# Latent cross attention: the order of the last round of a turn

**Profile.** The page is one execution under the profiler, slowest core; times in us unless marked ns, Lnnn a source line. Parts: engine busy times, 40 slices in busy tenths (PEclk is TensorE's granted clock), DMA queues, the critical chain, the costliest instruction groups (busy, mean ns, idle before and its releaser), DMA issues. The chain is left out here.

```text
span 3859.9 us, 99037 instructions
## 1 busy us (share of the span) xinstructions
PE 3103.3 (80%) x34558; PEld 2704.9 (70%) x34558; DVE 2558.5 (66%) x7485; ACT 1975.3 (51%) x4178; POOL 641.2 (17%) x768
## 2 busy tenths in 40 slices
PE   3449999999999976666399999999999999653574
PEld 3348888888888864444178888888888888542453
DVE  5558888888888845667477777776777777455000
ACT  1146666666766642333146666666666666321111
POOL 0223233233333310000211111111111111000101
PEclk7669999999999986776589999999999999865787
DMA  2132233232233210000111111111111111212511
GB/s 64 51 85 82 81 82 83 80 84 80 79 85 80 78 51 27 14 22 17 38 38 39 41 40 40 40 39 40 38 39 41 39 38 29 73 44 83 180 48 61
DMA packets 235435, 221.25 MB, mean 57 GB/s; under 512 B 69516, under 2 KB 228545, under 8 KB 234816
## 3 DMA queue, kind: packets, MB, share of 16 engines
q1 hardware_dynamic: 232896, 208.22, 19.1%
q0 software_dynamic: 2048, 6.68, 0.5%
HBM read 186.30 MB, written 28.39 MB: 56 GB/s over the span
## 5 line engine op out<-in xcount | busy, mean ns | idle before, releaser
L2016 DVE CUSTOM_DVE_ANT_0 xb_junk<-xb_ring,xb_mbias 128x372 bf16<-128x372 f32 (+2 forms) x1024 | 544.2, 573 | 176.2 <-PE xb_ring L1924 155.3
L1855 ACT ACTIVATE xb_P<-xb_sc 124x1024 f32<-124x1024 f32 (+1 forms) x416 | 426.2, 1027 | 374.5 <-PE xb_sc L1948 372.3
L879 PE MATMUL xa_acc<-xa_raw,xa_P 124*128 124x193 f32 x1664 | 315.6, 330 | 7.2 <-ACT xa_P L754 7.2
L1895 PE MATMUL xb_ring<-xb_xst,xb_whi 128*128 128x372 f32 (+2 forms) x768 | 262.2, 369 | 38.1 <-DVE xb_xst L1995 32.5
L1924 PE MATMUL xb_ring<-xb_khi,xb_qhi 64*128 64x372 f32 (+2 forms) x1024 | 269.0, 404 | 26.6 <-DVE xb_klo L2001 17.3
L1895 PE MATMUL xb_ring<-xb_whi,xb_xst 128*124 128x256 f32 (+1 forms) x1248 | 285.1, 291 | 2.8 <-DVE xb_maxes L2016 0.4
L1948 PE MATMUL xb_sc<-xb_qhi,xb_khi 64*124 64x256 f32 (+1 forms) x1664 | 281.9, 372 | 0.0
L879 PEld LDWEIGHTS xa_acc<-xa_raw,xa_P 124*128 124x128 f32 x1664 | 266.4, 189 | 18.6 <-ACT xa_P L754 12.1
L2001 DVE TENSOR_TENSOR xb_klo<-xb_ring,xb_khi 128x372 fp32r<-128x372 f32 (+2 forms) x256 | 138.6, 571 | 208.8 <-ACT xb_khi L1821 207.8
L865 PE MATMUL xa_sc<-xa_qblk,xa_kT 128*124 128x128 f32 x1664 | 238.6, 272 | 0.0
L1895 PEld LDWEIGHTS xb_ring<-xb_whi,xb_xst 128*124 128x124 f32 (+1 forms) x1248 | 215.8, 187 | 23.1 <-DVE xb_maxes L2016 15.8
(11 more groups left out here) (435 smaller groups left out, 8342.4 us busy)
## 6 DMA issues: line engine op xcount, KB each, us to landing
xa_raw<-in_ctx SPq DMA_DIRECT2D x64, 279.0 KB
ex_w<-in_W SPq DMA_DIRECT2D x16, 1024.0 KB, 10.0
xa_raw<-in_ctx SPq DMA_DIRECT2D x32, 372.0 KB
xa_xTr<-in_ctxT SPq DMA_DIRECT2D x64, 186.0 KB
xb_raw<-in_ctxT SPq DMA_DIRECT2D x64, 186.0 KB, 2.4
xa_xTr<-in_ctxT SPq DMA_DIRECT2D x32, 248.0 KB, 2.7
xb_raw<-in_ctxT SPq DMA_DIRECT2D x32, 248.0 KB
xa_mask<-in_mask SPq DMA_DIRECT2D x32, 200.1 KB, 5.4
```

Source lines behind the costliest of these rows:

```text
L879: i = nc.tensor.matmul(acc[:, o, :], w, raw[0:KEYS, t3, t, :], start=t == 0 and o == 0, stop=t == NKT - 1, skip_group_check=True)
L1855: nc.scalar.activation(P[0:w, pbuf(c, p), :], sc[(c + p) % 2][0:w, :], ACT.Exp).then_inc(sem("exped"), 1)
L1895: i = nc.tensor.matmul(out, l, r, start=k == 0, stop=k == 4)
L2016: v.tensor_tensor_reduce(out=junk[:, k, 0:w], in0=ring[f % 3][:, 0:w], in1=mbias[:, p, k0:k0 + w], scale=1.0, scalar=-3.0e38, op0=ALU.add, ...
```

**Starting point.**

| | us |
|---|---|
| median of three runs | 3859.05 |
| the profiled execution | 3861.68 |
| its span, from the first instruction to the last | 3859.9 |
| PE busy over the span | 3103.3 (80%) |
| DVE busy over the span | 2558.5 (66%) |
| ACT busy over the span | 1975.3 (51%) |
| POOL busy over the span | 641.2 (17%) |

**Computes.**

```
xn = layernorm(x, ln_x_g, ln_x_b)          # context, 192 channels
ln = layernorm(latents, ln_l_g, ln_l_b)    # latents, 256 channels
q  = ln @ Wq.T
kv = concatenate([xn @ Wkv.T, ln @ Wlkv.T], axis=1)
k, v = kv[..., :256], kv[..., 256:]        # then split into 4 heads of 64
qn = rmsnorm(q, qn_g) * SCALE
kn = rmsnorm(k, kn_g)
attn = einsum('bhid,bhjd->bhij', qn, kn)
attn = where(full_mask, attn, -finfo.max)
out  = einsum('bhij,bhjd->bhid', softmax(attn), v) @ Wo.T + bo
```

**Patch.** Only the list `ROUNDS` is changed, in its last two rounds and the tail:

```diff
-                  ("B", 5), ("PV", 4), ("A", 2), ("Yn", 2), ("STn", 1), ("Xn", 1), ("KT", 3), ("YAn", 2), ("SEn", 1), ("YBn", 2), ("Yn", 3),
-                  ("B", 6), ("PV", 5), ("A", 3), ("AL", 0), ("STn", 2), ("Xn", 2), ("mred", 0), ("YAn", 3), ("SEn", 2), ("YBn", 3),
-                  ("Kn", 0), ("RSn", 0), ("PV", 6), ("M", 0), ("F0", 0)]
+                  ("B", 5), ("PV", 4), ("A", 2), ("Yn", 2), ("STn", 1), ("Xn", 1), ("KT", 3), ("YAn", 2), ("SEn", 1), ("YBn", 2),
+                  ("B", 6), ("PV", 5), ("A", 3), ("AL", 0), ("mred", 0), ("STn", 2), ("Xn", 2), ("Yn", 3), ("SEn", 2),
+                  ("Kn", 0), ("RSn", 0), ("YAn", 3), ("YBn", 3), ("PV", 6), ("M", 0), ("F0", 0)]
```

**Outcome.** The kernel now needs 0.93% less time.

The changed kernel takes 3823.74 us (median of four runs, 3821.94 to 3828.57), the kernel before 3860.59 in the four runs beside it; the ratio is 0.9907, 95% interval 0.9894 to 0.9919. The forecast was 3824 in a range of 3815 to 3843. The profiled execution has a span of 3820.2 us against 3859.9, 39.7 less. Of this, 36.5 lie in the whole stage, which takes 1223.8 us from its first instruction to its last instead of 1260.3. Between the first and the last transposes of M on TensorE, a step that the change does not move, it is 37.3 (271.0 to 1401.9 before, 270.7 to 1364.3 after, by the rows of line 850). Between the first and the last mred it would be only 35.0, but mred is itself moved, so it is no yardstick here. The other 3 of the 39.7 fall into stages in which nothing was changed; runs of one and the same kernel lie further apart than that.

The account below looks back on a forecast made before the run. TensorE sets the pace, busy 34.38 of 36.37 us per steady turn, and stands ahead of K0 for A3's maxima. Saving 36.3 us less 1.2 from the median 3859.05 gives 3824 us, range 3815 to 3843.

Parts of the forecast that it names:

- A3 earlier: On DVE, A3 no longer queues behind Y3, so TensorE's 1.23 us wait ahead of K0 goes entirely in 30 turns.
- mred and X2 at nothing: On DVE, X2 ends 0.57 us later against A3 and mred earlier; both were costed at nothing.
- Y3 into the idle time: Y3's 1.28 us fits DVE's 1.32 us idle time ahead of RS0, with 0.30 to spare; RS0 comes 1.23 earlier.
- YA3 behind K0: On ACT, YA3 makes M's activation 0.17 us late, covered by almost 1 us before B0 on TensorE needs it.
- YB3 behind RS0: On DVE, about 0.24 us ahead of khat, under a 0.69 cover from POOL's augk; costed at 0.04 per turn.
- The second case: Rival: POOL's cover is smaller and YB3 delays khat, giving back 0.32 to 1.01 us per turn, 3833 to 3853; chance 0.28.
- The sum: Over 30 turns, 36.3 us saved less 1.2 given back, about 35; from the median 3859.05 it gives 3824.
- The moved wait: Rival: Y3 delays RS0 and khat, so TensorE waits in KT0 instead of K0; time stays at 3859; chance 0.06.
- the mutual wait of ACT and DVE: Rival: YB3 on DVE waits for ACT's late YA3, 3.2 less 1.92 us in 30 turns, about 3897; chance 0.04.

Follow-up runs that it names:

- The pad ahead of A3: Changed kernel plus one useless 1024-element DVE reduction per turn ahead of A3, where Y3 stood before: 3864.54 us, ratio 1.0011 to the kernel before.
- the two halves of the change: Changed kernel with mred put back behind X2: 3819.09 us; kernel before with only mred moved ahead of ST2 and X2: 3858.89 us.
- the third experiment: Changed kernel with YA3 back ahead of SE2 and YB3 back ahead of RS0, Y3 and mred still moved: 3897.43 us, ratio 1.0097 to the kernel before.
- The shorter pad: Changed kernel plus a useless 256-element DVE reduction per turn behind YB3, ahead of F0: 3825.12 us, ratio 0.9915 to the kernel before.
- the pad's run: Changed kernel plus a useless 1024-element DVE reduction per turn behind Y3, ahead of RS0: 3838.78 us, ratio 0.9946 to the kernel before.

**Why the prediction was right.**

*A3 earlier:* as reckoned. K0 was to start 1.23 earlier with nothing left of the wait; in the trace it starts at the end of ST2, and a steady turn is 1.24 shorter. The margin is as thin as the sum had it (0.02), since the weight load of K0 still waits 0.23 for the maximum. The pad ahead of A3 brings the wait back, which shows the cause.

*mred and X2 at nothing:* confirmed by the two halves of the change.

*Y3 into the idle time:* confirmed, but the slack was 0.17, not 0.30. The term that was mis-sized is mred: it begins 690.06 - 688.80 = 1.26 after A3 instead of the 1.14 at which X2 began there, since its first operation waits for AL's result, which X2 does not.

*YA3 behind K0:* confirmed. YA3 ends at 693.63 + 0.21 = 693.84; M's activation follows at 693.82, 0.55 after its transposes began, as before (0.56), so not even the 0.17 that I had allowed shows. What the old place would have cost is seen in the third experiment.

*YB3 behind RS0:* I took 0.04 a turn; KT0's wait did not change (0.50 against 0.51), so it is nothing. The shorter pad shows that this is owed to POOL's augk and how far it reaches. The second case, a smaller cover, did not occur; 0.54 of the cover was left. Its price was too low, though: 1.01 was the longest for both operations together in the kernel before, and where YB3 met augk, ahead of RS0 in the pad's run, a single one took 1.50. In the changed kernel YB3 is not caught, which the sum had not foreseen: kss lasts until mbias ends (693.50 + 1.53 = 695.03), and YB3's two operations start at 694.97 and 695.04, ahead of the cast that starts at 695.09. In the third experiment, where YB3 starts beside mbias, line 947 took 1.02. The rule of the Trainium skill ("SBUF — State Buffer", "Who interferes with whom"), that such operations can be kept waiting for the whole GpSimd instruction that started first, fits these rows.

*The sum:* 36.3 less 1.2 was forecast, about 35. The waits that went are 42.4 - 6.0 = 36.4, the 1.2 for YB3 was not paid, and the stage is 36.5 to 37.3 shorter, depending on the marks. Of that, 0.7 belongs to the loop's back edge (below), which the sum does not have. So the saving was forecast 1.4 to 2.2 us too low. That the time, 3823.74, still lies only 0.3 from the forecast is luck: the forecast started from 3859.05, and the kernel before took 3860.59 beside the changed one. The moved wait and the mutual wait of ACT and DVE did not occur; the 3.2 us in the price of the latter come from the stage's start (at 230.6), where no steady turn is.

**What to carry to other kernels.**

Where one engine is busy for 94% of a steady loop, look for the one wait that comes back each turn and ask what stands ahead of its releaser in that engine's queue; work that fitted into an idle gap a few steps later cost nothing there. Move the followers of that work on other engines with it: left where they were, they stopped their own queue, and the third experiment lost more than the change gained. A slack in front of an operation that waits for another engine's long instruction is real but has an edge, so measure it with a pad before filling it.

**What was not expected.**

The loop's back edge shows as one long turn, 40.06 us before and 38.10 after, with a wait of 2.26 and 1.52 that the profile puts to issue; in seven of the experiments this wait lay between 1.1 and 2.6 us (the third shows none), with no relation to the edit that I can see, and what sets it stays open. The wait is not the whole of that turn's extra length: TensorE's granted clock falls behind it, to a mean of 0.57 from 747 to 751 us before and 0.58 from 730 to 734 after, most of it at the lower level of 1.2 GHz, and TensorE is busy for 35.9 us of the turn instead of 34.4. The shorter pad showed that an excess of 0.06 us over a cover can cost 0.22 us a turn, when the next small DVE operation then meets a POOL instruction; and ahead of RS0 an operation of 0.15 us that started 0.05 behind augk took 1.50.
